# Who issues the last two stores of an expert pass: SyncE behind a wait for scatters, or ScalarE behind its own copies

## Chip, cores and metric

The kernel runs on one core of a Trainium2 chip. The metric is the device time of one execution in microseconds, the median of several runs; beside it stands one profiled execution with its own time.

## What is computed

A block of three parts works on 4 x 1024 tokens of 128 numbers: a sparse mixture of experts, causal attention, and the same mixture of experts again, each after a layer norm and added to the residual.

```
sel = sigmoid(xf @ expert_sel.T); sel_val, sel_idx = top_k(sel, 4)
h = einsum('nd,kde->nke', xf, keys)
out = einsum('nke,kev->nv', relu(h) * gates[:, :, None], values)

x = x + 0.5 * ffn(layernorm(x))
x = x + attention(layernorm(x))
x = x + 0.5 * ffn(layernorm(x))
```

There are 64 experts, of which each token uses four.

## The kernel before, in words

The 4096 tokens are 32 tiles of 128, and the work is done in two halves of 16 tiles (HALVES). Each of the two mixtures is thus two expert passes, four in all (ROUTES, r = 0 to 3; the text calls them pass one to four; the first and third have r % HALVES == 0). The order on TensorE is: routing of both halves, pass one, pass two, attention of the first half with the third routing, attention of the second half with the fourth routing, pass three, pass four, and a final join.

**Sorting by expert.** For each half GpSimd scatters every normalised token four times, once for each chosen expert, into a buffer in HBM, sorted_in (`scatter`, line 436; 64 indirect DMAs, line 446). The sorted rows form NG = 32 groups of 4 x 128 rows. An expert pass goes over them: SyncE loads a group (`load`, L357), TensorE transposes it (L586), ScalarE copies that out (sxT, L899), VectorE copies the keys of the group's experts (wk, L1335), TensorE does the first matmul (L599), ScalarE the relu (hT, L905), TensorE the second matmul (L610), ScalarE copies the result to yout, a buffer of two groups (L913), and SyncE stores it to sorted_out in HBM (`store`, L364). The engines run skewed: the transposes are two groups ahead, the first matmul one.

**Gathering back.** GpSimd gathers four rows for each token from sorted_out into yg, a ring of eight tiles (`gather`, line 450; 64 indirect DMAs for a half, line 462). It starts only when all 32 groups of that pass are stored: line 453 waits for both semaphores y_stored. VectorE multiplies them by the gates and adds them to res (`combine_pair`, L1310, eight operations for two tiles). For pass one and the tiles 0 to 13 that happens during pass two, a pair after every fourth group (`pair_after`, line 1356); tiles 14 and 15 and those of pass two follow within the attention (`combine_next`). In pass two ScalarE also does the first normalisation of the attention, between its copies of the groups 30 and 31 (lines 918 to 921); VectorE gives it the shift after the last pair of tiles in the pass.

**Order on GpSimd:** scatter(0), scatter(1), gather(0), gather(1), scatter(2), scatter(3), gather(2), and the join's own gathers. Scatter(1) runs beside pass one and scatter(3) beside pass three.

**Order on SyncE's queue,** which the change touches: in the last eight groups of each pass (line 385) it issues the load that is still due and the store of the group, one after the other. In passes one and three, after the store of group 29 (g == NG - 3), it waits until the next half's scatter has landed (`scatter_done`, lines 345 and 391), issues the first four loads of the next pass, and only then the stores of the groups 30 and 31. The fifth and sixth load of the next pass follow; each waits for a transpose of that pass. A `store` waits for ScalarE's copy by y_ready (line 363). ScalarE's copy waits until the store of two groups before has landed (y_stored).

Of the kernel before, what the change touches and what calls it, by code (L numbers as in the profile page):

```python
# [20 lines left out]
def moe_attention_macaron_kernel(nc, x, Wq, bq, Wk, bk, Wv, bv, expert_sel, keys, values, out):  # L21
# [9 lines left out]
    HALVES = 2  # L31
# [8 lines left out]
    NG = -(-(HT * TOP + E - 1) // SG)  # L40
# [3 lines left out]
    LAG = UN // 2  # L44
# [22 lines left out]
    with ctx:  # L67
        def sb(name, shape, dt=fp32):
            return ctx.enter_context(nc.sbuf_tensor(name, shape, dt))
# [4 lines left out]
        def sem(name):  # L74
            return ctx.enter_context(nc.semaphore(name))
# [7 lines left out]
        Ys_g = [a.rearrange("(p g q) d -> g p q d", q=SG, p=P) for a in Ys]  # L83
# [10 lines left out]
        yout = sb("yout", [P, 2, SG, D])  # L94
# [162 lines left out]
        y_ready = sem("y_ready")  # L257
        y_stored = [sem(f"y_stored{s}") for s in range(2)]
# [40 lines left out]
        def skewed(eng, r, step, begin, rest):  # L299

            if begin:
                for g in range(-2, 0):
                    step(g, r * NG + g, g)
            if not rest:
                return
            first_turn = 1 if r in (0, LAST) else 0
            for g in range(first_turn * UN):
                step(g, r * NG + g, g)
            with eng.Fori(first_turn, (NG - UNROLLED[r]) // UN) as i:
                for u in range(UN):  # L310
                    step(None, i * UN + (r * NG + u), u)
            for g in range(NG - UNROLLED[r], NG):
                step(g, r * NG + g, g)
# [3 lines left out]
        def _(sp):  # L317
# [27 lines left out]
            def scatter_done(r):  # L345

                sp.wait_ge(scattered[r % HALVES], 16 * TOP * HT * (r // HALVES + 1))

            for r in range(ROUTES):
                h = r % HALVES  # L350
                n0 = r * NG

                def load(g, n, s, h=h):

                    if not isinstance(n, int) or n >= UN:
                        sp.wait_ge(slots_turned, n - (UN - 1))
                    sp.dma_start(xin[:, s, :, :], Xs_g[h][bass.ds(g, 1)].rearrange("o p q d -> (o p) q d")  # L357
                                 if not isinstance(g, int) else Xs_g[h][g]).then_inc(xin_loaded[s], 16)

                Y_to = Ys_rows if r == LAST else Ys_g[h]  # L360

                def store(g, n, s, Y_to=Y_to):
                    sp.wait_ge(y_ready, n + 1)
                    sp.dma_start(Y_to[bass.ds(g, 1)].rearrange("o p q d -> (o p) q d")  # L364
                                 if not isinstance(g, int) else Y_to[g],
                                 yout[:, s, :, :]).then_inc(y_stored[s], 16)

                if h == 0:
                    scatter_done(r)
                    if r >= HALVES:  # L370

                        sp.wait_ge(z_added, 2 * BT * (NT // HT))
                    for g in range(UN):
                        load(g, n0 + g, g % UN)
                if r >= HALVES:

                    sp.wait_ge(combined, HT * (r - HALVES + 1))
                for g in range(UN, UN + 2):
                    load(g, n0 + g, g % UN)
                turns = (NG - UN - 2) // UN  # L380
                with sp.Fori(0, turns) as i:
                    for u in range(UN):
                        load(i * UN + (UN + 2 + u), i * UN + (n0 + UN + 2 + u), (2 + u) % UN)
                        store(i * UN + u, i * UN + (n0 + u), u % 2)
                for g in range(turns * UN, NG):
                    if g + UN + 2 < NG:
                        load(g + UN + 2, n0 + g + UN + 2, (g + UN + 2) % UN)
                    store(g, n0 + g, g % 2)
                    if h == 0 and g == NG - 3:

                        scatter_done(r + 1)
                        for k in range(UN):
                            load(k, n0 + NG + k, k, h=1)
# [410 lines left out]
        def _(act):  # L804
# [14 lines left out]
            def inverse_spread(idx, c):  # L819
                act.wait_ge(stats_ready, idx + 1)  # L820
                nc.scalar.activation(lnv[:, c, :], var[:, c, :], ACT.Ln, bias=eps_c[:, 0:1]).then_inc(ln_ready, 1)
                act.wait_ge(ln_ready, idx + 1)
                nc.scalar.activation(rstd[:, c, :], lnv[:, c, :], ACT.Exp, scale=-0.5).then_inc(rstd_ready, 1)

            def normalise(idx, c, tile0, rows=CH):
                act.wait_ge(shift_ready, idx + 1)
                for q in range(rows):
                    last = nc.scalar.activation(xln[:, tile0 + q, :], res[:, tile0 + q, :], ACT.Identity,  # L828
                                                bias=shift[:, c, q:q + 1], scale=rstd[:, c, q:q + 1])
                last.then_inc(normed, 1)  # L830
# [61 lines left out]
            def experts(r, begin=True, rest=True):  # L892
                def step(g, n, u):
                    if g is None or g + 2 < NG:
                        m = n + 2
                        act.wait_ge(slots_turned, m + 1)
                        if not isinstance(m, int) or m >= 2:
                            act.wait_ge(h_mm, m - 1)
                        nc.scalar.copy(sxT[:, u % 2, :], bank01[:, u % 2, :]).then_inc(sxT_ready, 1)  # L899
                    if g is None or (g >= -1 and g + 1 < NG):  # L900
                        m = n + 1
                        act.wait_ge(h_mm, m + 1)
                        if not isinstance(m, int) or m >= 2:
                            act.wait_ge(y_mm, m - 1)
                        nc.scalar.activation(hT[:, (u + 1) % 2, :], bank23[:, (u + 1) % 2, :], ACT.Relu).then_inc(h_ready, 1)  # L905
                    if g is None or g >= 0:
                        act.wait_ge(y_mm, n + 1)

                        if not isinstance(n, int):
                            act.wait_ge(y_stored[u % 2], n * 8 - 8 * (u % 2))  # L910
                        elif n >= 2:
                            act.wait_ge(y_stored[u % 2], 16 * (n // 2))
                        nc.scalar.copy(yout[:, u % 2, :, :].rearrange("p q d -> p (q d)"), bank45[:, u % 2, :]).then_inc(y_ready, 1)  # L913
                    if r == LAST - 1 and g is not None and g - (NG - UNROLLED[r]) in (16, 17):
                        gates_out(g - (NG - UNROLLED[r]) - 16)
                    if r == LAST and g in (0, 1):
                        gates_out(BUILT // 2 + g)
                    if r == 1 and g == NG - 2:
                        inverse_spread(ATT_BASE[0], 0)
                        act.wait_ge(scattered[0], 16 * TOP * HT)  # L920
                        normalise(ATT_BASE[0], 0, 0)

                skewed(act, r, step, begin, rest)

            def attend(pair):
# [70 lines left out]
            def gates_out(c):  # L996
                act.wait_ge(spread_mm, c + 1)
                for t in (2 * c, 2 * c + 1):
                    last = nc.scalar.copy(block_gates[t], spread_place(t)[:, P:2 * P])
                last.then_inc(block_gates_out, 1)  # L1000
# [544 lines left out]
```

## Time and profile before

| | |
|---|---|
| median of 3 runs | 692.97 us (691.63 to 695.07) |
| profiled execution, its time | 692.71 us |
| its span, first to last instruction | 690.9 us |
| mean granted TensorE clock | 0.893 |
| TensorE busy | 511.0 us, 74% |
| GpSimd busy | 454.9 us, 66% |
| VectorE busy | 366.0 us, 53% |
| ScalarE busy | 338.2 us, 49% |

All later times are microseconds from the start of the span. Pass one ends near 197, pass two runs from 203 to 288, the attention until 460, pass three from 473 to 572 and pass four to 650. In a timeline row stand the start, the duration, the engine, the line, the operation, what it writes and reads, and in brackets the idle time of that engine before it and what ended it. SPq and ACTq are the instruction queues of SyncE and ScalarE in which DMAs are issued; such a row has the time of the issue, not of the transfer. PE is TensorE, PEld its weight load, DVE is VectorE, ACT is ScalarE, POOL is GpSimd.

### The profile page before, as it was taken

How to read it: one execution, taken by the hardware profiler on the slowest of the kernel's cores; microseconds unless marked ns; L12 is line 12 of the kernel's file. 1: busy time of each engine (PE TensorE's matmuls, PEld its weight loads, DVE VectorE, ACT ScalarE, POOL GpSimd, SP SyncE). 2: the span in 40 equal slices, each digit the busy share in tenths (PEclk: the TensorE clock that was granted, in tenths of full speed). 3: DMA queues.
4: the chain of work that ended last, by engine and by line, in shares of the span. 5: the costliest groups of instructions: out<-in, count | busy, mean ns of one | idle time of the engine just before them, and what ended most of it. 6: DMA issues, size and time to landing. Idle time of an engine off the chain costs nothing.

```text
span 690.9 us, 14587 instructions
## 1 busy us (share of the span) xinstructions
PE 511.0 (74%) x3813; PEld 457.5 (66%) x3818; DVE 366.0 (53%) x1752; ACT 338.2 (49%) x686; POOL 454.9 (66%) x487
## 2 busy tenths in 40 slices
PE   3504000899959999587884699844999999998887
PEld 3304000899959989455672467643999898998786
DVE  5797700233312555546578935672566535565672
ACT  6123000577736766564652556522666556776500
POOL 2067777777746777777765477771777764777772
PEclk9997555899979999799995699975899999999989
DMA  8999911888857987311111011113687648999794
GB/s 319 360 312 369 383 49 54 261 285 287 269 167 244 292 261 252 115 53 55 53 48 34 28 54 51 55 49 103 213 283 233 218 150 244 280 284 276 207 340 170
DMA packets 80639, 134.07 MB, mean 194 GB/s; under 512 B 12432, under 2 KB 37584, under 8 KB 78544
## 3 DMA queue, kind: packets, MB, share of 16 engines
q1 hardware_dynamic: 64896, 96.75, 42.7%
q0 software_dynamic: 15616, 36.73, 16.8%
q8 instruction: 21, 0.34, 0.2%
q14 instruction: 26, 0.21, 0.1%
q10 hardware_dynamic: 80, 0.03, 0.0%
HBM read 64.26 MB, written 69.21 MB: 193 GB/s over the span
## 4 chain that ended last, share of the span: by engine, by line
PE 34%; POOL 29%; issue 15%; DVE 9%; DMA 8%; ACT 4%; SPq 1%; DVEq 0%; ACTq 0%; POOLq 0%
POOL sorted_in L446 18%; POOL yg L462 11%; PE bank L599 6%; PE bank L610 6%; DMA sorted_out<-yout 5%; PE bank L683 4%; PE bank L586 3%; PE bank L758 3%; PE bank L735 3%; DVE res L1310 2%; PE bank L748 2%; ACT xln L828 1%; PE bank L524 1%; DVE stats L1040 1%; PE bank L512 1%
## 5 line engine op out<-in xcount | busy, mean ns | idle before, releaser
L446 POOL DMA_INDIRECT sorted_in<-xln,pos x256 | 251.0, 980 | 135.8 <-issue 77.1
L462 POOL DMA_INDIRECT yg<-sorted_out,pos x192 | 184.8, 962 | 81.8 <-issue 71.3
L1335 DVE COPY wk<-keys_sb 128x128 f32 x512 | 90.4, 259 | 165.4 <-PE bank L599 148.2
L599 PE MATMUL bank<-sxT,wk 128*128 128x128 f32 x1024 | 140.3, 281 | 4.3 <-ACT sxT L899 4.3
L610 PE MATMUL bank<-vals_sb,hT 128*128 x1024 | 136.2, 277 | 0.3 <-issue 0.3
L586 PE MATMUL bank<-ident,xin 128*128 128x128 f32 x512 | 81.2, 285 | 74.6 <-DMA xin<-sorted_in 51.8
L599 PEld LDWEIGHTS bank<-sxT,wk 128*128 128x128 f32 x1024 | 128.3, 197 | 6.9 <-ACT sxT L899 5.9
L610 PEld LDWEIGHTS bank<-vals_sb,hT 128*128 128x128 f32 x1024 | 125.4, 193 | 0.8 <-issue 0.5
L899 ACT COPY sxT<-bank 128x512 f32<-128x512 f32 x128 | 75.6, 590 | 102.9 <-PE bank L586 102.8
L586 PEld LDWEIGHTS bank<-ident,xin 128*128 128x128 f32 x512 | 63.0, 147 | 77.8 <-issue 76.8
L913 ACT COPY yout<-bank 128x512 f32<-128x512 f32 x128 | 74.9, 585 | 50.7 <-PE bank L610 31.7
L905 ACT ACTIVATE hT<-bank 128x512 f32<-128x512 f32 x128 | 76.7, 599 | 34.9 <-PE bank L599 33.9
L1310 DVE SCALAR_TENSOR_TENSOR res<-yg,gate,res (+1 forms) x192 | 53.2, 348 | 44.0 <-DMA yg<-sorted_out,pos 43.7
L512 PE MATMUL bank<-ident,xln 128*128 128x128 f32 x96 | 20.8, 356 | 48.4 <-ACT xln L828 48.3
L512 PEld LDWEIGHTS bank<-ident,xln 128*128 128x128 f32 x96 | 14.1, 181 | 52.1 <-ACT xln L828 40.7
L828 ACT ACTIVATE xln<-res,shift,rstd 128x128 f32<-128x128 f32 x92 | 37.9, 483 | 7.2 <-DVE shift L1044 7.2
L735 PE MATMUL bank<-work 128*128 128x512 f32 (+3 forms) x96 | 36.5, 491 | 3.4 <-DVE xin L1398 1.8
L758 PE MATMUL bank<-xin,work 128*128 128x128 f32 x288 | 37.2, 275 | 0.0
L980 ACT COPY work<-bank 128x128 f32<-128x128 f32 (+7 forms) x32 | 20.3, 635 | 29.6 <-PE bank L748 29.6
L758 PEld LDWEIGHTS bank<-xin,work 128*128 128x128 f32 x288 | 34.5, 192 | 0.0
L1437 DVE TENSOR_REDUCE nmax<-bank 128x1 f32<-128x128 f32 (+7 forms) x32 | 24.1, 754 | 11.6 <-PE bank L738 11.5
L969 ACT ACTIVATE work<-bank,nmax 128x128 f32<-128x128 f32 (+7 forms) x32 | 23.8, 744 | 11.3 <-DVE nmax L1437 11.2
(161 smaller groups left out, 571.2 us busy)
## 6 DMA issues: line engine op xcount, KB each, us to landing
xin<-sorted_in SPq DMA_DIRECT2D x128, 256.0 KB
sorted_out<-yout SPq DMA_DIRECT2D x128, 256.0 KB
sorted_in<-work SPq DMA_DIRECT2D x16, 1024.0 KB, 12.4
sorted_in<-xln,pos POOLq DMA_INDIRECT x256, 2.2
yg<-sorted_out,pos POOLq DMA_INDIRECT x192
res<-in_L_attn_x_dram SPq DMA_DIRECT2D x8, 256.0 KB, 5.7
out_dram<-res SPq DMA_DIRECT2D x8, 256.0 KB, 3.6
vals_sb<-sorted_out,restart POOLq DMA_INDIRECT x16, 6.0
```

The source lines that it names most:

```text
L446: nc.gpsimd.indirect_dma_start(out=Xs[h], out_offset=bass.IndirectOffsetOnAxis(ap=pos[:, t, k:k + 1], axis=0), in_=xln[:, t, :], in_offset ...
L462: nc.gpsimd.indirect_dma_start(out=yg[:, m % YR, k, :], out_offset=None, in_=Ys[h], in_offset=bass.IndirectOffsetOnAxis(ap=pos[:, h * HT + ...
L586: last = nc.tensor.transpose(bank01[:, s, q * P:(q + 1) * P], xin[:, u, q, :], ident[:, :])
L599: last = nc.tensor.matmul(bank23[:, s, q * P:(q + 1) * P], wk[:, u, q, :], sxT[:, s, q * P:(q + 1) * P], start=True, stop=True)
L610: last = nc.tensor.matmul(bank45[:, s, q * D:(q + 1) * D], hT[:, s, q * P:(q + 1) * P], vals_sb[:, bass.ds(e, 1), :].rearrange("p o d -> p ...
L735: last = nc.tensor.matmul(score_bank[j % 2][:, c, 0:n], QT[:, row, i * P:(i + 1) * P], KT[:, row, c * 512:c * 512 + n], start=True, stop=n ...
L758: last = nc.tensor.matmul(bank23[:, j % 2, 0:D], PT[:, j % 2, n * P:(n + 1) * P], V[:, row, n, :], start=(n == 0), stop=(n == i))
L899: nc.scalar.copy(sxT[:, u % 2, :], bank01[:, u % 2, :]).then_inc(sxT_ready, 1)
L905: nc.scalar.activation(hT[:, (u + 1) % 2, :], bank23[:, (u + 1) % 2, :], ACT.Relu).then_inc(h_ready, 1)
L913: nc.scalar.copy(yout[:, u % 2, :, :].rearrange("p q d -> p (q d)"), bank45[:, u % 2, :]).then_inc(y_ready, 1)
L1310: ins = nc.vector.scalar_tensor_tensor(tile_of(res, at), row, gate[:, bass.ds(at, 1), k:k + 1].rearrange("p o d -> p (o d)"), tile_of(res, ...
L1335: last = nc.vector.tensor_copy(wk[:, s, q, :], keys_sb[:, bass.ds(e, 1), :].rearrange("p o d -> p (o d)"))
```

## The change

In passes one and three SyncE no longer issues the stores of the last LAG = 2 groups (30 and 31). ScalarE issues them from its own queue, each right behind its copy of that group, after waiting for this copy's own count on y_ready. SyncE's wait for the scatter and its loads stay where they are. Passes two and four aren't touched.

```diff
                     if g + UN + 2 < NG:
                         load(g + UN + 2, n0 + g + UN + 2, (g + UN + 2) % UN)
-                    store(g, n0 + g, g % 2)
+                    if h == 1 or g < NG - LAG:
+                        store(g, n0 + g, g % 2)
                     if h == 0 and g == NG - 3:

                         scatter_done(r + 1)
@@
                             act.wait_ge(y_stored[u % 2], 16 * (n // 2))
                         nc.scalar.copy(yout[:, u % 2, :, :].rearrange("p q d -> p (q d)"), bank45[:, u % 2, :]).then_inc(y_ready, 1)
+                        if r % HALVES == 0 and g is not None and g >= NG - LAG:
+                            act.wait_ge(y_ready, n + 1)
+                            act.dma_start(Ys_g[0][g], yout[:, u % 2, :, :]).then_inc(y_stored[u % 2], 16)
```

## Rows read from the trace of the kernel before

**Rows 1.** Waits of the whole span: engine, line waited for, us, times, longest.

```profile
...
DVE res L1310 <- DMA yg<-sorted_out,pos: 43.7, 18, 5.4
```

**Rows 2.** The page's part 4, the chain's shares by engine and line.

```profile
...
PE 34%; POOL 29%; issue 15%; DVE 9%; DMA 8%; ACT 4%; SPq 1%; DVEq 0%; ACTq 0%; POOLq 0%
POOL sorted_in L446 18%; POOL yg L462 11%; PE bank L599 6%; PE bank L610 6%; DMA sorted_out<-yout 5%; PE bank L683 4%; PE bank L586 3%; PE bank L758 3%; PE bank L735 3%; DVE res L1310 2%; PE bank L748 2%; ACT xln L828 1%; PE bank L524 1%; DVE stats L1040 1%; PE bank L512 1%
```

**Rows 3.** Chain of waits, first hand-over: start, us, what.

```profile
...
198.71 2.24 DMA sorted_in<-xln,pos
...
203.25 5.75 DMA sorted_out<-yout
```

**Rows 4.** Timeline of SyncE's queue, first hand-over.

```profile
...
200.97 1.77 SPq L357 DMA_DIRECT2D xin<-sorted_in  x4
202.78 0.90 SPq L364 DMA_DIRECT2D sorted_out<-yout  x2
```

**Rows 5.** Timeline of ScalarE (ACT), end of pass one to end of pass two.

```profile
...
196.24 0.58 ACT L913 COPY yout<-bank 128x512 f32<-128x512 f32 x1 [0.46 <-DMA sorted_out<-yout]
204.84 0.58 ACT L899 COPY sxT<-bank 128x512 f32<-128x512 f32 x1 [8.02 <-PE bank L586]
...
210.48 0.58 ACT L913 COPY yout<-bank 128x512 f32<-128x512 f32 x1 [0.29 <-PE bank L610]
...
246.27 0.58 ACT L913 COPY yout<-bank 128x512 f32<-128x512 f32 x1 [0.29 <-PE bank L610]
...
250.43 0.59 ACT L913 COPY yout<-bank 128x512 f32<-128x512 f32 x1 [0.95 <-PE bank L610]
...
265.99 0.58 ACT L913 COPY yout<-bank 128x512 f32<-128x512 f32 x1 [0.29 <-PE bank L610]
...
269.92 0.58 ACT L913 COPY yout<-bank 128x512 f32<-128x512 f32 x1 [0.46 <-PE bank L610]
...
280.53 0.58 ACT L913 COPY yout<-bank 128x512 f32<-128x512 f32 x1 [0.30 <-PE bank L610]
...
281.34 0.20 ACT L823 ACTIVATE rstd<-lnv 128x4 f32<-128x4 f32 x1
286.07 1.65 ACT L828 ACTIVATE xln<-res,shift,rstd 128x128 f32<-128x128 f32 x4 [4.52 <-DVE shift L1044]
287.62 0.56 ACT L913 COPY yout<-bank 128x512 f32<-128x512 f32 x1
```

**Rows 6.** Timeline of GpSimd (POOL), starts of the first and second gather.

```profile
...
209.83 1.00 POOL L462 DMA_INDIRECT yg<-sorted_out,pos  x1 [10.17 <-DMA sorted_out<-yout]
...
291.04 0.94 POOL L462 DMA_INDIRECT yg<-sorted_out,pos  x1 [1.19 <-issue]
```

**Rows 7.** Timeline of VectorE (DVE), pass two's end and the first attention.

```profile
...
282.09 2.21 DVE L1310 SCALAR_TENSOR_TENSOR res<-yg,gate,res 128x128 f32<-128x128 f32 x8 [3.62 <-DMA yg<-sorted_out,pos]
...
285.82 0.15 DVE L1044 TENSOR_TENSOR shift<-mean,rstd 128x4 f32<-128x4 f32 x1
...
322.40 2.19 DVE L1310 SCALAR_TENSOR_TENSOR res<-yg,gate,res 128x128 f32<-128x128 f32 x8 [1.78 <-DMA yg<-sorted_out,pos]
...
333.10 2.19 DVE L1310 SCALAR_TENSOR_TENSOR res<-yg,gate,res 128x128 f32<-128x128 f32 x8
```

**Rows 8.** Timeline of ScalarE's own queue, the kernel's start.

```profile
...
0.85 0.55 ACTq L806 DMA_DIRECT2D work<-in_L_ffn_expert_sel_dram  x1
```

**Rows 9.** Chain of waits in pass four.

```profile
...
598.47 4.01 DMA sorted_out<-yout
```

**Rows 10.** Timeline of all engines, second hand-over.

```profile
...
571.68 1.39 SPq L364 DMA_DIRECT2D sorted_out<-yout  x2
...
572.60 1.23 ACT L899 COPY sxT<-bank 128x512 f32<-128x512 f32 x2
...
574.93 0.66 PE L586 MATMUL bank<-ident,xin 128*128 128x128 f32 x4 [0.54 <-DMA xin<-sorted_in]
...
577.68 0.97 POOL L462 DMA_INDIRECT yg<-sorted_out,pos  x1 [11.08 <-issue]
```

## Prediction

> **What bounds the kernel now.** I read the waits first, then the chain of waits that ended last, then each queue's timeline around the edit. The waits show that VectorE lost 43.7 us in 18 waits for gathered rows [rows 1]; in the chain's shares GpSimd's two indirect lines stand with 29% beside TensorE's 34% [rows 2]. So a gather that starts earlier is worth something wherever VectorE waits for it.
>
> Between the first and second expert pass the chain shows where the first gather's start comes from [rows 3]: the last scatter of the second half (198.71, landed 200.95), then SyncE's four loads, then a store of yout issued at about 203.2 that took 5.75 us, then the gather. SyncE's timeline shows the loads from 200.97 and the two stores from 202.78 [rows 4]: in program order line 391 waits for the second half's scatter, and the stores of groups 30 and 31 stand behind that wait and behind four loads. Yet ScalarE had begun the copy of group 31 at 196.24 [rows 5], so its data was ready at 196.82 and lay there for 6.4 us. GpSimd needs all 32 stores for line 453; it idles 10.17 us, from 199.66 to 209.83 [rows 6].
>
> From there GpSimd issues the 64 gathers of one half, until 289.85, while VectorE adds a pair of tiles in every fourth step of pass two. The seventh and last pair in that pass starts at 282.09 after 3.62 us of waiting for its gather [rows 7]. VectorE's delays reach TensorE twice: ScalarE's yout copies, (246.27 - 210.48) / 16 = 2.24 us apart in the first sixteen groups, show 246.27 to 250.43 and 265.99 to 269.92 [rows 5]. And they reach the end of the pass: lines 918 to 921 put the attention's first normalisation between yout 30 (280.53) and yout 31 (287.62), and it waits for VectorE's shift of 285.82 [rows 5, 7]. Group 31 is thus stored late, and the second gather starts only at 291.04 [rows 6].
>
> **The change part by part.** First hand-over, moved work: two issues leave SyncE and go to ScalarE, which waits for its own copy and then issues. The trace has one issue by ScalarE, 0.55 us [rows 8]. Twice 0.55 us is 1.1 us, and ScalarE is idle for 8.02 us before 204.84 [rows 5]: cost nothing; without that cover it would be 1.1 us on the first step of pass two. SyncE's wait and loads stay where they are, so pass two starts when it did; only its fifth and sixth load move up past two issues, and they aren't needed until four groups later.
>
> When is the first gather free? Group 31 is ready at 196.82. The nearest store that nothing delays is that of group 31 in pass two: its copy ends at 288.18 and the gather follows at 291.04, 2.86 us later [rows 5, 6]. So 196.82 + 2.86 = 199.7, against GpSimd's own end at 199.66 plus the 0.30 us that stand between two of its issues. The first gather starts at 200.0, 9.8 us earlier. If the store lands in 5.75 us as now, with the 0.8 us from there to 209.83, it is 203.4, 6.4 us earlier; the 2.86 us is the nearer row, since it has no four loads ahead of it.
>
> What is late next? The seventh pair's rows land 9.8 us earlier, at 272.3. TensorE's two stalls go: 4.16 - 2.24 = 1.92 and 3.93 - 2.24 = 1.69, together 3.61 us, so yout 30 is copied at 280.53 - 3.61 = 276.9. VectorE needs 3.73 us from the start of the pair to the shift (282.09 to 285.82), so it is ready at 276.0 [rows 7]. ScalarE's two small operations end 1.01 us after the copy begins (280.53 to 281.54), so at 277.9, and are now the later [rows 5]. Then the shift (0.05 later), the 0.25 us to the normalisation and the 1.55 us from its start to the copy (286.07 to 287.62): yout 31 is copied at 279.75 instead of 287.62, 7.87 us earlier, and the second gather starts at 283.2 instead of 291.04. GpSimd has then been idle since 289.85 - 9.8 = 280.05: its idle time there grows from 1.19 to 3.1 us, a wait for pass two itself.
>
> After that the second gather paces the attention: the pair at 322.40 still waits 1.78 us for its rows (so do the two before it), and the next, at 333.10, waits for nothing [rows 7]. Work between is ready earlier, but the gather lets through 7.87 us. From 333 on, everything follows in the same order, scatter, pass three and pass four included, so I carry the 7.87 us to the end.
>
> What can eat into it: in pass two gather, loads and stores now overlap from the start. The bound is the pace of pass four, which runs wholly beside a gather: there one store stands in the chain with 4.01 us [rows 9]. One yout buffer then turns in 4.01 + 0.80 = 4.81 us (copy, issue and release are the 0.80), 2.40 us a group. If the stores went like that in every group, yout 30 would come at 210.48 + 30 x 2.40 = 282.5 and the gain of TensorE would be gone; but in this pass the sixteen groups before the first stall ran at 2.24 us with the gather already under way [rows 5]. Without the stalls the sum above has (276.9 - 210.48) / 30 = 2.21 us a group. I take 0.4 us for the difference, an estimate, between nothing and 1.8 us (2.27 us a group).
>
> Second hand-over, passes three to four. SyncE issues the two stores at 571.68 and about 572.7, right behind the copies, since GpSimd's last scatter was issued by 577.68 - 11.08 = 566.6 [rows 10]; nothing waits there that could go. ScalarE's issue now stands ahead of the copies of the next pass's inputs: row 572.60 moves back by up to 0.55 us. What hides it is TensorE's wait of 0.54 us at 574.93 for a load [rows 10]. The gather at 577.68 depends on the same two stores and moves by as little. I take 0; the ends are -0.3 (the fifth load earlier) and +0.6 us.
>
> By the Trainium skill, page "DMA: Bandwidth & Descriptors", section "Issuing engines are not separate DMA queues", transfers started by several engines interleave on the same 16 DMA engines and all that is saved is the time to issue. That speaks against the change, and is rival (c).
>
> Sum: the profiled execution took 692.71 us; 692.71 - 7.87 + 0.4 + 0 = 685.2. The median of the runs is 0.26 above that execution, so I give 685.5.
>
> **Rivals.**
>
> (a) Main case, 685.5: gain 7.5 us, held by pass two's own end. With both costs at their worst (1.8 and 0.6) the gain is 5.5, 687.5; with neither, and 0.3 gained in the fourth pass, 8.2: 684.8. Chance 0.78.
>
> (b) All of the first gather's 9.8 us comes through: 683.1. It needs the second gather not to wait for pass two's last store. Against it: yout 31 stands behind the normalisation in ScalarE's order. Chance 0.04.
>
> (c) Only issue time is saved: the store of group 31 takes what it takes because the DMA engines are busy, and the gather moves by two issues, 0.9 us: 692.0. For it: the 5.75 us landing. Against it: the data was ready 6.4 us before the store was issued, and no transfer but scatters was under way in that time [rows 4, 5]. The Trainium skill's rule just named would give this time. With it goes the case that a later wait (attention, third pass) gives back a good part of the gain, between 688 and 693. Chance 0.14.
>
> (d) Slower: the stores of pass two land more slowly beside an earlier gather, and ScalarE's copies wait for their buffer in each step. It decides from the point where yout 30 comes at 284.8, that is (284.8 - 210.48) / 30 = 2.48 us a group, or a landing of 2 x 2.48 - 0.80 = 4.16 us for every store. At 4.5 us, 2.65 us a group, yout 30 comes at 290.0 and the kernel takes 698. For it: 4.01 and 5.75 us stand in the trace. Against it: the same gather already overlapped the same pass at 2.24 us a group. Chance 0.04.
>
> **How the numbers follow.** The predicted time is that of (a). The range takes in its 684.8 to 687.5, on the fast side (b) at 683.1, and on the slow side part of (c), up to 689.2; what is left out is most of (c), and (d). A measurement of this kernel can tell about 0.5% (3.5 us) from no change: faster means below 689.5. Faster: (a) 0.78, (b) 0.04 and 0.04 of (c), where less is given back: 0.86. Same: the other 0.10 of (c). Slower: (d), 0.04.
>
> **What the profile of after would show.** Right: two issues on ScalarE's own queue near 195.9 and 196.9; GpSimd's first yg row near 200 with less than 1 us of idle time before it; none of the seven pairs of pass two waits over a microsecond; yout 31 near 280; a new idle time of about 3 us before GpSimd's second gather near 283; the second hand-over at the same distances as before. Wrong: the first gather later than 202 (the landing was the cost, not the place in the queue); yout copies 2.4 us apart in pass two (the DMA engines); the second gather 7 us earlier but the end not (the attention or the scatters are bound by something else).

## The result and the profile after

The kernel with the change took 688.11 us (median of 7 runs, 685.08 to 689.74), the kernel before 693.16 us on the same chip: ratio 0.992, 95% interval 0.9898 to 0.9942. Two more sets of runs of the same change, in two later jobs (a job is a series of runs on one chip), gave 0.989 (0.986 to 0.9921) and 0.9908 (0.9887 to 0.9929). The medians fell by 5.05, 7.12 and 5.95 us. The profiled execution took 689.38 us, with a span of 687.7 us; it is one of the longer of its seven.

**First hand-over.** First the timeline of ScalarE and its own queue (ACTq) of the changed kernel, around the end of pass one; in the changed kernel yout is L914, sxT L900 and the new issue L917.

```profile
...
195.79 0.58 ACT L914 COPY yout<-bank 128x512 f32<-128x512 f32 x1 [0.29 <-PE bank L611]
196.41 0.36 ACTq L917 DMA_DIRECT2D sorted_out<-yout  x1
196.96 0.58 ACT L914 COPY yout<-bank 128x512 f32<-128x512 f32 x1 [0.58 <-DMA sorted_out<-yout]
197.58 0.34 ACTq L917 DMA_DIRECT2D sorted_out<-yout  x1
205.29 0.59 ACT L900 COPY sxT<-bank 128x512 f32<-128x512 f32 x1 [7.74 <-PE bank L587]
```

The two issues stand right behind the copies of the groups 30 and 31 (the second is the one that [rows 5] has at 196.24): issue at 197.58 for a copy that ended at 197.54, 0.36 and 0.34 us on the queue, and ScalarE is still idle for 7.74 us behind them. SyncE's queue and GpSimd's timeline:

```profile
...
185.80 9.32 SPq L364 DMA_DIRECT2D sorted_out<-yout  x5
201.24 8.14 SPq L357 DMA_DIRECT2D xin<-sorted_in  x7
```

```profile
...
198.98 0.95 POOL L447 DMA_INDIRECT sorted_in<-xln,pos  x1 [0.30 <-issue]
200.46 0.98 POOL L463 DMA_INDIRECT yg<-sorted_out,pos  x1 [0.52 <-issue]
...
283.59 0.94 POOL L463 DMA_INDIRECT yg<-sorted_out,pos  x1 [3.23 <-issue]
```

SyncE now issues seven loads in a row where [rows 4] had two stores between them. The last scatter was issued by 199.94; GpSimd's idle time before its first gather is 0.52 us and not 10.17 [rows 6], and the gather starts 9.37 us earlier, 2.92 us after the end of group 31's copy. The second starts 7.45 us earlier, after 3.23 us of idle time.

**Pass two and the attention,** ScalarE's rows first, VectorE's below (the pairs are L1314 here).

```profile
...
211.20 0.58 ACT L914 COPY yout<-bank 128x512 f32<-128x512 f32 x1 [0.29 <-PE bank L611]
...
277.39 0.58 ACT L914 COPY yout<-bank 128x512 f32<-128x512 f32 x1 [0.30 <-PE bank L611]
...
278.20 0.20 ACT L824 ACTIVATE rstd<-lnv 128x4 f32<-128x4 f32 x1
278.70 1.65 ACT L829 ACTIVATE xln<-res,shift,rstd 128x128 f32<-128x128 f32 x4 [0.29 <-DVE shift L1048]
280.25 0.56 ACT L914 COPY yout<-bank 128x512 f32<-128x512 f32 x1
```

```profile
...
255.85 2.27 DVE L1314 SCALAR_TENSOR_TENSOR res<-yg,gate,res  x8 [0.28 <-issue]
...
272.36 2.19 DVE L1314 SCALAR_TENSOR_TENSOR res<-yg,gate,res 128x128 f32<-128x128 f32 x8 [1.46 <-DMA yg<-sorted_out,pos]
...
304.92 2.19 DVE L1314 SCALAR_TENSOR_TENSOR res<-yg,gate,res 128x128 f32<-128x128 f32 x8 [2.90 <-DMA yg<-sorted_out,pos]
...
314.94 2.19 DVE L1314 SCALAR_TENSOR_TENSOR res<-yg,gate,res 128x128 f32<-128x128 f32 x8
...
325.65 2.19 DVE L1314 SCALAR_TENSOR_TENSOR res<-yg,gate,res 128x128 f32<-128x128 f32 x8
```

TensorE's two stalls are gone: between yout 0 and yout 30 stand 30 groups in 66.19 us, 2.206 us each. Pass two itself began a little later, though: yout 0 at 211.20 and not at 210.48 [rows 5]. The wait for VectorE's shift is 0.29 us instead of 4.52 [rows 5], and yout 31 starts at 280.25. Of the seven pairs of pass two the fifth waits for nothing long, the seventh still 1.46 us. At 304.92 VectorE waits 2.90 us for rows of the second gather, but at 314.94 and 325.65 no more, where [rows 7] had 1.78 us at the first of the two. In the whole span the waits for gathered rows, 43.7 us in 18 waits in [rows 1], are 26.2 us in 15:

```profile
...
DVE res L1314 <- DMA yg<-sorted_out,pos: 26.2, 15, 5.4
```

In the chain that ended last GpSimd's share fell from 29 to 13%, and TensorE's rose from 34 to 61% [rows 2]:

```profile
...
PE 61%; POOL 13%; issue 11%; DVE 9%; ACT 4%; DMA 2%; ACTq 0%; DVEq 0%; POOLq 0%
```

**Where the gain went on its way to the end.** The same points in both traces, in microseconds:

| point | before | after | gain |
|---|---|---|---|
| first gather starts | 209.83 | 200.46 | 9.37 |
| second gather starts | 291.04 | 283.59 | 7.45 |
| third scatter starts | 387.01 | 379.61 | 7.40 |
| fourth scatter starts | 484.16 | 476.06 | 8.10 |
| third gather starts | 577.68 | 573.51 | 4.17 |
| join's gather starts | 654.05 | 650.47 | 3.58 |
| end of the span | 690.9 | 687.7 | 3.2 |

The gain is whole until pass three begins; 3.93 us are lost between the fourth scatter and the third gather. Two things happen there. The first, at pass three's start, is in TensorE's rows (L587, L600 here, L586, L599 before); after first, before second:

```profile
...
474.37 0.66 PE L587 MATMUL bank<-ident,xin 128*128 128x128 f32 x4 [1.78 <-DVE prod L1167]
...
480.00 2.04 PE L600 MATMUL bank<-sxT,wk 128*128 128x128 f32 x8 [2.74 <-issue]
```

```profile
...
482.46 1.11 PE L586 MATMUL bank<-ident,xin 128*128 128x128 f32 x4 [1.78 <-DVE prod L1163]
...
487.84 1.46 PE L599 MATMUL bank<-sxT,wk 128*128 128x128 f32 x8
```

VectorE copies the keys of the third group (group 2) just ahead of TensorE's second row in both traces, first after, then before:

```profile
...
479.17 1.27 DVE L1339 COPY wk<-keys_sb 128x128 f32 x8 [1.07 <-issue]
```

```profile
...
487.04 1.30 DVE L1335 COPY wk<-keys_sb 128x128 f32 x8 [0.84 <-issue]
```

So that group starts 7.84 us earlier (480.00 against 487.84), and the gain is still whole. But before, TensorE had run at its lower level (1.11 us for four transposes), was busy until then, and had risen: the eight matmuls took 1.46 us. In the changed kernel it had run at the higher one (0.66 us), stood 2.74 us for the keys, and was low again, 2.04 us for the same eight. The stretches of 4 us around this place, after:

```profile
...
476.00:480.00 4.00, 1.26 (x13) 1.05 (x11) 2.83 (x18) 1.67 (x3) 3.02 (x4) 0.92 0.65 178
480.00:484.00 4.00, 4.00 (x19) 4.00 (x20) 2.25 (x16) 0.73 (x2) 3.09 (x4) 0.50 0.34 112
484.00:488.00 4.00, 4.00 (x28) 4.00 (x27) 0.90 (x5) 2.33 (x5) 3.08 (x4) 0.73 0.58 186
```

The granted clock (the column before the DMA share) is 0.50 from 480 to 484, the lower of its two levels (1.2 and 2.4 GHz). From the fourth scatter's start to the last copy of pass three's results it took 90.84 us (476.06 to 566.90), before 87.95; the same stretch is 87.6 to 87.9 us in all ten traces of the experiments below. So these 2.9 us belong to this execution; in the eleven other traces the four transposes that begin pass three take 1.11 us, the lower level. In a1's trace, of the same kernel, the eight matmuls of group 2 then take 1.39 us, much as before. In a2's, of the same kernel too, TensorE had risen one step earlier (0.60 us for the transposes at 481.24), stood 1.09 us at this place and then took 1.13 us for the eight matmuls; its stretch is 87.94 us, so an earlier rise does not by itself make the pass longer.

The second is the second hand-over, of which these are the rows after:

```profile
...
566.90 0.58 ACT L914 COPY yout<-bank 128x512 f32<-128x512 f32 x1 [0.47 <-PE bank L611]
...
567.51 0.34 ACTq L917 DMA_DIRECT2D sorted_out<-yout  x1
567.95 1.07 ACT L900 COPY sxT<-bank 128x512 f32<-128x512 f32 x2 [0.47 <-ACT yout L914]
...
569.66 0.66 PE L587 MATMUL bank<-ident,xin 128*128 128x128 f32 x4
...
573.51 0.97 POOL L463 DMA_INDIRECT yg<-sorted_out,pos  x1 [14.73 <-issue]
```

ScalarE's copies of the inputs start 1.05 us after that of yout 31 (566.90) instead of 0.49 us (572.60 in [rows 10] after 572.11), which is the added issue, and TensorE does not see it: the next yout comes 5.24 us after yout 31, before 5.30. But GpSimd's gather starts 6.61 us after that copy instead of 5.57.

### The profile page after: what moved, and what is told of

Read it like the earlier page. It is cut to its first block, busy times and chain, and to the rows that moved or that the text cites. A ratio compares the mean times of both kernels' runs of the same rounds, so it can differ in the third digit from the quotient of the medians.

```text
span 687.7 us, 14591 instructions
## 1 busy us (share of the span) xinstructions
PE 515.8 (75%) x3817; PEld 461.8 (67%) x3818; DVE 366.4 (53%) x1752; ACT 337.8 (49%) x686; POOL 454.7 (66%) x487
## 3 DMA queue, kind: packets, MB, share of 16 engines
q10 hardware_dynamic: 656, 1.08, 0.4%
## 4 chain that ended last, share of the span: by engine, by line
PE 61%; POOL 13%; issue 11%; DVE 9%; ACT 4%; DMA 2%; ACTq 0%; DVEq 0%; POOLq 0%
PE bank L600 17%; PE bank L611 16%; POOL sorted_in L447 9%; PE bank L587 9%; PE bank L684 4%; POOL yg L463 4%; PE bank L759 3%; PE bank L736 3%; DVE res L1314 2%; PE bank L749 2%; DVE stats L1044 1%; PE bank L525 1%; ACT xln L829 1%; PE bank L513 1%; DVE left L1068 1%
## 5 line engine op out<-in xcount | busy, mean ns | idle before, releaser
L600 PE MATMUL bank<-sxT,wk 128*128 128x128 f32 x1024 | 141.0, 282 | 5.7 <-issue 3.0
L587 PE MATMUL bank<-ident,xin 128*128 128x128 f32 x512 | 81.0, 284 | 73.8 <-DMA xin<-sorted_in 51.0
L600 PEld LDWEIGHTS bank<-sxT,wk 128*128 128x128 f32 x1024 | 129.2, 198 | 7.8 <-ACT sxT L900 4.1
L900 ACT COPY sxT<-bank 128x512 f32<-128x512 f32 x128 | 75.4, 590 | 101.8 <-PE bank L587 101.0
L587 PEld LDWEIGHTS bank<-ident,xin 128*128 128x128 f32 x512 | 62.7, 147 | 76.9 <-issue 76.4
L914 ACT COPY yout<-bank 128x512 f32<-128x512 f32 x128 | 74.9, 585 | 52.3 <-PE bank L611 32.1
L1314 DVE SCALAR_TENSOR_TENSOR res<-yg,gate,res (+1 forms) x192 | 53.2, 348 | 27.2 <-DMA yg<-sorted_out,pos 26.2
L749 PE MATMUL bank<-ident,work 128*128 128x128 f32 x144 | 22.3, 283 | 10.1 <-ACT work L973 10.1
```

What stands on the lines that cost most here:

```text
L587: last = nc.tensor.transpose(bank01[:, s, q * P:(q + 1) * P], xin[:, u, q, :], ident[:, :])
L600: last = nc.tensor.matmul(bank23[:, s, q * P:(q + 1) * P], wk[:, u, q, :], sxT[:, s, q * P:(q + 1) * P], start=True, stop=True)
L1314: ins = nc.vector.scalar_tensor_tensor(tile_of(res, at), row, gate[:, bass.ds(at, 1), k:k + 1].rearrange("p o d -> p (o d)"), tile_of(res, ...
```

## The experiments

All ratios are against the kernel before on the same chip in the same job; the first four runs share one job, the next four another, the last two a third. The interval is 95%.

| label | first hand-over | second | else | ratio | interval |
|---|---|---|---|---|---|
| e1_first_only | ScalarE | SyncE | | 0.9881 | 0.9853 to 0.9909 |
| e2_third_only | as before | ScalarE | | 1.0015 | 0.9994 to 1.0037 |
| e3_sp_ahead | SyncE, ahead of the wait | SyncE | | 0.9886 | 0.9856 to 0.9916 |
| e4_norm_after | ScalarE | ScalarE | normalisation later | 0.990 | 0.9869 to 0.9932 |
| a1_change_again | ScalarE | ScalarE | | 0.989 | 0.986 to 0.9921 |
| e5_sp_ahead_norm_after | SyncE, ahead | SyncE | normalisation later | 0.9889 | 0.9859 to 0.992 |
| e6_gather_held | ScalarE | ScalarE | gather held to 211 | 1.0023 | 1.0003 to 1.0043 |
| e7_gather_half | ScalarE | ScalarE | gather held to 205.7 | 0.9957 | 0.9937 to 0.9978 |
| a2_change_more | ScalarE | ScalarE | | 0.9908 | 0.9887 to 0.9929 |
| e8_both_more | as e5 | | | 0.9856 | 0.9832 to 0.9881 |

**Only the first hand-over.**

```diff
-                    if h == 1 or g < NG - LAG:
+                    if r != 0 or g < NG - LAG:
...
-                        if r % HALVES == 0 and g is not None and g >= NG - LAG:
+                        if r == 0 and g is not None and g >= NG - LAG:
```

> Only the first hand-over (passes one to two) goes through ScalarE; the third pass's two stores stay with SyncE. Theory A (the first hand-over brings the whole gain, and the second costs about 1 us because its two stores now land beside loads that moved up): GpSimd's first gather near 200.5, second near 283.6, and a time 0 to 1.5 us below that of the change, ratio to before 0.990 to 0.992; from ScalarE's copy of group 31 in the third pass to the third gather about 5.6 us as before, not 6.6 as after. Theory B (both hand-overs give a part of the 5 us): the time lies between before and the change, ratio 0.995 to 0.997.

Ratio 0.9881, a median of 687.63 against 695.06 us, 7.43 us less: the whole gain is here, and a little more than the expected 0.990 to 0.992. The first gather started at 201.36, 0.31 us after the last scatter, which started 1.12 us later in this execution than in the changed kernel's (200.10 against 198.98); the second started at 284.85. What was expected of the second hand-over failed: the third gather came 7.85 us after the copy of group 31, the longest of all traces, though SyncE issued the stores. The rows show why:

```profile
...
565.50 1.39 SPq L364 DMA_DIRECT2D sorted_out<-yout  x2
...
571.12 1.12 PE L587 MATMUL bank<-ident,xin 128*128 128x128 f32 x4 [2.72 <-DMA xin<-sorted_in]
...
573.78 0.98 POOL L463 DMA_INDIRECT yg<-sorted_out,pos  x1 [13.37 <-issue]
```

TensorE waited 2.72 us for the third load of pass four: the load landed late and, by the gather's start, so did the stores. So one trace of this place proves little, and the question is taken up with all of them below.

**Only the second hand-over.**

```diff
-                    if h == 1 or g < NG - LAG:
+                    if r != 2 or g < NG - LAG:
...
-                        if r % HALVES == 0 and g is not None and g >= NG - LAG:
+                        if r == 2 and g is not None and g >= NG - LAG:
```

> Only the second hand-over (passes three to four) goes through ScalarE. Theory A: the first gather stays near 209.8 and the second near 291; the third gather starts about 6.6 us after the copy of group 31 instead of 5.6; ratio to before 1.000 to 1.002. Theory B: ratio 0.995 to 0.998, and the third gather comes earlier, relative to that copy, than before.

Ratio 1.0015; the interval just includes 1. GpSimd waited 10.26 us before its first gather at 209.92, as before. The third gather came 6.77 us after the copy, as theory A said. Theory B (0.995 to 0.998) is outside the interval.

**The third gather over all traces.** Time from the start of the copy of pass three's last group to the third gather, in microseconds:

| who issues the two stores | each trace |
|---|---|
| SyncE | 5.57 (before), 7.85 (e1), 5.78 (e3), 4.75 (e5), 5.75 (e8) |
| ScalarE | 6.61 (after), 6.77 (e2), 6.38 (e4), 6.80 (a1), 6.47 (e6), 6.19 (e7), 6.58 (a2) |

The medians are 5.75 and 6.58 us. Issued by ScalarE, 0.04 us after the copy, the stores' end reaches GpSimd 0.8 us later in the median; SyncE's loads of the groups 4 to 6, which are no longer behind them, are under way at the same time. Whether it is those loads or the other queue was not separated by a run. The first hand-over speaks for the loads: there the first of them is issued at most 0.4 us before the gather starts, and where GpSimd had to wait for the last store, its gather came 2.92 (after), 3.03 (a1), 2.92 (a2) and 2.90 us (e4) after the end of the copy with ScalarE's issue, 2.89 (e5) and 2.92 us (e8) with SyncE's.

**SyncE issues them itself, ahead of its wait.** Nothing is issued by ScalarE; the third pass is as before.

```diff
-                    store(g, n0 + g, g % 2)
+                    if r != 0 or g < NG - LAG:
+                        store(g, n0 + g, g % 2)
                     if h == 0 and g == NG - 3:
+                        if r == 0:
+                            for late in range(NG - LAG, NG):
+                                store(late, n0 + late, late % 2)
```

> The first pass's stores 30 and 31 stay with SyncE but stand ahead of its wait for the second scatter; nothing is issued by ScalarE, and the third pass is as before. If the place in the order was the whole cost, the traces match the kernel with only the first hand-over on ScalarE: first gather 200 to 200.6, second near 283.5, ratio 0.990 to 0.992, no difference between the two beyond 1 us. If the second queue itself brings something (stores that run beside other transfers of SyncE's ring), this one is slower than that one by over 1 us and its store of group 31 lands later than 2.9 us after its issue.

```profile
...
186.15 12.43 SPq L364 DMA_DIRECT2D sorted_out<-yout  x7
202.33 7.74 SPq L357 DMA_DIRECT2D xin<-sorted_in  x7
```

```profile
...
201.32 0.98 POOL L466 DMA_INDIRECT yg<-sorted_out,pos  x1 [0.30 <-issue]
...
283.88 0.94 POOL L466 DMA_INDIRECT yg<-sorted_out,pos  x1 [2.07 <-issue]
```

Seven stores in a row, then the loads; first gather 201.32 (0.30 us of idle time), second 283.88, ratio 0.9886 against 0.9881. The place in the order was the cost; the second queue brings nothing that these runs can tell (the intervals reach 0.3% to either side).

**The normalisation after group 31.**

```diff
-                    if r == 1 and g == NG - 2:
+                    if r == 1 and g == NG - 1:
                         inverse_spread(ATT_BASE[0], 0)
```

> The change, and in pass two the attention's first normalisation on ScalarE comes after the copy of group 31 instead of before it. Theory A (the second gather is held by the last store of pass two, which stands behind that normalisation): yout 31 is copied about 2 us earlier (near 278), GpSimd's idle time before the second gather falls from 3.2 to about 1.2 us, the pairs of VectorE near 294.9 and 304.9 come about 2 us earlier, and the time falls by 1 to 2 us against the change (ratio to before 0.989 to 0.991). Rival (the attention's own chain is as late as the gather): the second gather comes 2 us earlier, VectorE's attention rows near 315 to 325 do not move by more than 0.7 us, and the time stays within 1 us of the change.

```profile
...
278.33 0.59 ACT L914 COPY yout<-bank 128x512 f32<-128x512 f32 x1 [0.30 <-PE bank L611]
279.41 0.59 ACT L914 COPY yout<-bank 128x512 f32<-128x512 f32 x1 [0.49 <-PE bank L611]
...
280.72 1.65 ACT L829 ACTIVATE xln<-res,shift,rstd 128x128 f32<-128x128 f32 x4 [0.29 <-DVE shift L1048]
```

```profile
...
283.15 0.94 POOL L463 DMA_INDIRECT yg<-sorted_out,pos  x1 [1.12 <-issue]
```

The copy of group 31 now comes 1.08 us after that of group 30 (2.86 us in the change), and GpSimd's idle time before the second gather fell from 3.23 to 1.12 us; from the first to the second gather it took 81.62 us instead of 83.13. So 2.1 of the 3.2 us that GpSimd waited there came from group 31's place behind the normalisation; the other 1.1 us remain, since the copy of group 31 ended at 280.00 and the gather stands 3.15 us behind it. The move gains 1.5 us in the trace and not 2.1, since the 64 gathers themselves took 0.6 us more (80.5 against 79.9 us). In the time it can't be told: 0.990, within the spread of the change itself. What was expected of the attention can't be read from this trace alone: the pairs near 294.9 and 304.9 came 0.4 and 0.3 us earlier and not 2, but the first gather was itself 1.07 us later (201.53). All traces together show it at the end of the experiments.

**The change again, and the gather held back.** a1 has no edit. In e6 and e7 one line is added in front of the first gather.

> The change itself, beside the three below and the kernel before on one chip. If ScalarE's issue in the third pass costs what the kernel with only that edit suggested (ratio 1.0015), the ratio is 0.989 to 0.991, about 1 us above the one with only the first hand-over (0.988). If that was noise, 0.987 to 0.989. The traced pass three of the first look had a pause of 2.7 us at its start and a low clock after it (2.9 us longer from the fourth scatter's start to the copy of group 31 than in all five other traces); if it was that execution alone, this trace has 87.8 to 88.0 us there, and a second gather 82 to 83.5 us after the first.

Ratio 0.989. No pause at pass three's start (87.89 us for the stretch that was 90.84), 81.86 us from gather to gather, third gather 94.69 us after the fourth scatter's start (before 93.52, the first trace of the change 97.45). In this execution the last store held the first gather (201.14) for 1.56 us, the seventh pair waited 3.50 us for its rows, and the normalisation waited 1.10 us for VectorE's shift:

```profile
...
201.14 0.98 POOL L463 DMA_INDIRECT yg<-sorted_out,pos  x1 [1.56 <-DMA sorted_out<-yout]
...
274.07 2.19 DVE L1314 SCALAR_TENSOR_TENSOR res<-yg,gate,res 128x128 f32<-128x128 f32 x8 [3.50 <-DMA yg<-sorted_out,pos]
...
278.03 1.65 ACT L829 ACTIVATE xln<-res,shift,rstd 128x128 f32<-128x128 f32 x4 [1.10 <-DVE shift L1048]
```

e6 adds this line:

```diff
+                if r == 0:
+                    gp.wait_ge(h_mm, NG + 2)
                 for t in tiles:
```

> The change, with GpSimd's first gather held until the first matmul of group 1 of pass two is done, near the 209.8 of before. Everything else of the change stays: the stores' place, SyncE's earlier loads. If all of the gain flows through the first gather's start, the pairs of VectorE wait as before, the second gather comes 81.2 us after the first, near 291, and the ratio is 0.999 to 1.002. If other parts of the change bring something, the ratio is below 0.997.

```profile
...
211.00 0.98 POOL L465 DMA_INDIRECT yg<-sorted_out,pos  x1 [11.31 <-PE bank L602]
...
292.35 0.94 POOL L465 DMA_INDIRECT yg<-sorted_out,pos  x1 [0.88 <-issue]
```

The hold was 1.2 us too long (211.00), and the second gather followed 81.35 us later. The seven pairs wait 21.5 us in all, 19.7 before. Ratio 1.0023 (1.0003 to 1.0043), 8.3 us above a1's median, and with that too long hold just above the expected 1.002. With the stores early and only the gather late, the gain is gone: all of it that can be told flows through the first gather's start.

```diff
+                if r == 0:
+                    gp.wait_ge(slots_turned, NG + 1)
                 for t in tiles:
```

> The change, with GpSimd's first gather held until the first transpose of pass two, about half way (205 to 206). By the working of the prediction the start of the second gather is the later of two chains: the one through the seventh pair's rows moves with the first gather, the one through TensorE's pace does not, and the first gather has about 2 us of slack before its chain is the later. So 5 us later costs about 3: second gather near 286.5 to 287.5, ratio 0.992 to 0.995. Rival, the gain is linear in the gather's start: half of it, about the same ratio but VectorE's waits for rows near 5 us in total more than in the change. Rival, saturation: the gather had 5 us to spare, ratio 0.988 to 0.990 as in the change.

```profile
...
205.74 0.98 POOL L465 DMA_INDIRECT yg<-sorted_out,pos  x1 [6.04 <-PE bank L589]
...
286.75 0.94 POOL L465 DMA_INDIRECT yg<-sorted_out,pos  x1 [0.68 <-issue]
```

The second gather came at 286.75, within what was expected, and 3.75 us later than in a1 (283.00) for a first gather 4.60 us later (201.14). The median is 3.57 us above a1's; the ratio, 0.9957, lies just above the expected 0.992 to 0.995. The rival that the gather has 5 us to spare (0.988 to 0.990) is thus out. The linear one is not: on the line between a1 and e6 the median would be 3.9 us above a1's, the second gather 4.4 us later; by the two chains it would be about 3; measured are 3.6 and 3.75, with intervals of 0.2 to 0.3% (1.4 to 2 us). The waits for rows of the seven pairs, 16.1 us in all, are 8.3 us more than a1's 7.8, where the linear rival wanted about 5 more. Nor did a1's trace have the 2 us of slack that was assumed: its normalisation waited 1.10 us for VectorE, so there the chain through the rows was already the later one, and between its gathers stand 81.86 us against 81.01 here. In the first trace of the change (0.29 us for the shift, 83.13 us between the gathers) it was TensorE's. So how much the first gather can slip before it costs differs from execution to execution, and these runs don't size it.

**The change and the best order, once more.** e5 and e8 are one kernel: e3's edit and e4's edit.

> SyncE issues the first pass's last stores ahead of its wait (nothing on ScalarE), and the attention's first normalisation comes after the copy of group 31. Theory: the two gains add, since the second only takes away the wait that the first turned up: time from the first gather to the second 81.5 us instead of 82.5 to 83.1, third pass's scatter about 1 us earlier, ratio 0.985 to 0.988, the best so far. Rival: the third pass's start absorbs it (scatter of the third pass 1 us earlier, but TensorE's clock and the loads take it back); ratio 0.988 to 0.990.

> The change once more, to size the gain between the two results so far (ratios 0.992 and 0.989). If the first result's execution with the long third pass was one of a kind, the ratio is 0.988 to 0.991 and the traced time from the fourth scatter's start to the third gather's is 93.5 to 95 us, not 97.5; if the change brings that pause in a good part of its executions, the ratio is 0.991 to 0.993 and the trace may show it again.

> SyncE's order and the later normalisation once more, beside the change on the same chip. Theory: 1 to 2 us below the change (the second gather's wait is shorter by 1 us, the third hand-over is SyncE's); second gather 81.4 to 81.8 us after the first. Rival: no difference that can be told.

Of the pair e5 and a1 the medians were 686.21 and 687.13 us, no difference that can be told. The rival's ratio held there, but not its reason: the third scatter started at 379.35 in e5 and at 379.32 in a1, so there was nothing for pass three to absorb. Of the pair e8 and a2 they were 685.60 and 690.54 us, with intervals that don't overlap (up to 0.9881, from 0.9887). The 4.94 us between them are more than the 1 to 2 us expected, and only 2.64 us stand between the two profiled executions. This order is twice the lowest of its job, once clearly so, and beats the kernel before in both jobs; it was not run beside e1 and e3, whose ratios (0.9881 and 0.9886) lie between its own two. From the first to the second gather e5 took 81.62 and e8 80.77 us, a1 81.86 and a2 83.51. In a2 the long pass three did not show either: 94.52 us from the fourth scatter to the third gather.

The traces also show how far the later normalisation carries. From the first gather to the third scatter, through the attention, it took 177.95 (e4), 177.91 (e5) and 176.86 us (e8) with it, and 179.15 (after), 178.18 (a1), 179.83 (a2), 180.16 (e1) and 178.94 us (e3) without: 1.2 us less in the median, with no overlap. So the attention does not take it back. In the medians only e8 against a2 shows a difference, and there the second hand-over differs too.

## Why the prediction was right, and what was mis-sized

**What bounded the start of the first gather: right.** The store's place behind SyncE's wait, not the transfer. Forecast 200.0 with a landing of 2.86 us; it was 200.46, 2.92 us after a copy that ended 0.72 us later than in the trace of before. e3 shows that it is the order alone, e6 that nothing else of the change brings time that can be told. Rival (c) would have had the landing of 5.75 us come back; with the store issued early it did not. The Trainium skill ("DMA: Bandwidth & Descriptors", "Issuing engines are not separate DMA queues") states that DMAs of all issuing engines run on the same 16 DMA engines, and that issuing from several saves only the time to issue. e3 and e1 agree with the first part: 0.9886 from SyncE's queue, 0.9881 from ScalarE's. The second part would have given rival (c)'s 692.0 us here, and the measurement decides against it: both are some 7.5 us faster than before, because the change, like the other order in the same queue, takes away a wait in front of an issue and not only the issue.

**What is late next: the chain is right, the closeness in part luck.** Forecast yout 30 at 276.9 plus 0.4 us for the transfers, measured 277.39; yout 31 forecast 279.75 plus 0.4, measured 280.25; second gather 283.2 plus 0.4, measured 283.59; idle time before it 3.1, measured 3.23 us. The order of the waits is as worked out: ScalarE's two small operations, the shift, the normalisation, the copy, 2.86 us from yout 30 to yout 31 against 2.85. But the 0.4 us for slower transfers did not come: the 30 groups took 66.19 us where the sum without it had 66.42. Pass two began 0.72 us later in this execution (211.20 against 210.48), and that made the points agree. And that none of the seven pairs waits over a microsecond was wrong: the seventh waited 1.46 us, and in a1's trace three did, the longest 3.50 us. In that trace the second gather came at 283.00 all the same. The chance for (b), all 9.8 us, was rightly small; e4 shows that 2.1 us of the wait before the second gather were the normalisation's. The slowdown of (d) did not come: 2.206 us a group beside the gather.

**Carried to the end: right until pass three,** 7.40 us at the third scatter. With the first hand-over alone, in e1 and e3, it holds to the end: the medians fell by 7.43 and 7.58 us, where the sum gives 7.5.

**The second hand-over: the term that was mis-sized.** It was put at 0, between -0.3 and +0.6 us. The 0.55 us on ScalarE's copies came as worked out (0.56) and was hidden, as TensorE's rows show (5.24 us to the next yout, 5.30 before). But "the gather at 577.68 depends on the same two stores and moves by as little" was too easy: the third gather comes 0.8 us later in the median of the traces, 1.04 us in the changed kernel's own, outside the ends of that term. In the time, e2 alone has 0.15% (1.0 us) more, with an interval from -0.06 to +0.37%, which includes zero. The forecast gain of 7.5 less this 1.0 is 6.5 us; the three measured gains are 5.05, 7.12 and 5.95 us, on average 6.0. The half microsecond that is left is within what the sets differ by.

**The profiled execution's 3.3 us** (692.71 to 689.38) is less than the medians say, and 2.9 us of it went at pass three's start, with the pause of 2.74 us and the low clock after it, seen in one trace of twelve. How often it comes in executions that weren't traced stays open.

## What to carry to other kernels

An issue that needs little can stand for microseconds behind a wait of its queue that has nothing to do with it: look in the timeline of the issuing queue for the gap between the time when data is ready and its issue, and for who waits on the completion of everything. Moving the issue ahead of the wait in the same queue did as much here (0.9886) as moving it to another engine (0.9881), and puts nothing on another engine. Where the same edit is made in two places, look at each: here one of them had no such gap, and in the traces the gather behind it came 0.8 us later.

## What the runs showed of the hardware that was not expected

Stores issued by ScalarE 0.04 us behind their copy, beside SyncE's loads, let the waiting gather start 6.2 to 6.8 us after the copy began, those issued by SyncE 4.8 to 5.8 us in four of five traces. At the first hand-over, ahead of the loads, both took 2.9 to 3.0 us from the copy's end. An issue takes 0.34 to 0.37 us of ScalarE's queue and not the 0.55 us of the first one in the kernel. And in one trace a TensorE that began a pass at the higher clock ended it later: it ran into a wait of 2.74 us, its clock was at 0.50 for the next four microseconds, and the pass took 2.9 us more than in the traces where it began low.
